# Decoder layer on eight cores: the inverse root mean square of the first attention as one multiply-add and one power on GpSimd

**Trace summary.** The page is one execution under the profiler, slowest core; times in us unless marked ns, Lnnn a source line. Parts: engine busy times, 40 slices in busy tenths (PEclk is TensorE's granted clock), DMA queues, the critical chain, the costliest instruction groups (busy, mean ns, idle before and its releaser), DMA issues.

```text
span 323.9 us, 4363 instructions; the slowest of 8 cores (315.0 to 323.9 us)
## 1 busy us (share of the span) xinstructions
PE 300.6 (93%) x1419; PEld 245.1 (76%) x1419; DVE 280.6 (87%) x415; ACT 238.9 (74%) x440; POOL 98.7 (30%) x127
## 2 busy tenths in 40 slices
PE   6788987979999999999999999999999998699996
PEld 2566766867788787888888888888887875578885
DVE  3499998979889798698897989789899998999993
ACT  4389984957759577796889877777788696768760
POOL 1121078558585585640003213122133000000000
PEclk9979999998888888888888888888899999989999
DMA  6999998595585956869599997878669775869910
GB/s 161 302 353 343 334 318 285 199 298 192 197 292 189 289 189 211 286 221 294 201 298 309 325 350 249 274 272 290 241 218 306 260 230 185 264 233 299 321 53 32
DMA packets 13414, 82.31 MB, mean 254 GB/s; under 512 B 1744, under 2 KB 2256, under 8 KB 3920
## 3 DMA queue, kind: packets, MB, share of 16 engines
q1 hardware_dynamic: 13392, 82.04, 76.7%
HBM read 81.77 MB, written 0.26 MB: 253 GB/s over the span
## 4 chain that ended last, share of the span: by engine, by line
PE 47%; DVE 21%; POOL 17%; issue 7%; DMA 3%; ACT 3%; SPq 1%; POOLq 0%; DVEq 0%; ACTq 0%
DVE w_low L595 11%; PE ps_proj L119 9%; PE ps_proj L121 9%; PE ps_proj L120 9%; POOL ssq L1010 5%; PE ps_turn L1140 5%; POOL ssq L1012 4%; DMA raw<-in_v 3%; POOL ssq L1006 3%; PE ps_out L119 3%; PE ps_out L120 3%; PE ps_out L121 3%; POOL ssq L1008 3%; POOL z L1015 3%; PE ps_score L1241 2%
## 5 line engine op out<-in xcount | busy, mean ns | idle before, releaser
L595 DVE TENSOR_TENSOR w_low<-raw,w_high 128x1024 fp32r<-128x1024 f32 x150 | 184.9, 1268 | 6.1 <-ACT w_high L314 6.0
L314 ACT ACTIVATE w_high<-raw 128x1024 fp32r<-128x1024 f32 x150 | 150.1, 1066 | 9.5 <-DMA raw<-in_v 3.2
L119 PE MATMUL ps_proj<-w_high,xt_high 128*128 128x512 f32 x152 | 66.3, 436 | 4.9 <-DVE w_low L595 3.9
L121 PE MATMUL ps_proj<-w_high,xt_low 128*128 128x512 f32 x152 | 63.6, 418 | 0.0
L120 PE MATMUL ps_proj<-w_low,xt_high 128*128 128x512 f32 x152 | 63.4, 417 | 0.0
L119 PEld LDWEIGHTS ps_proj<-w_high,xt_high 128*128 128x128 f32 x152 | 31.3, 206 | 13.3 <-DVE w_low L595 5.7
L121 PEld LDWEIGHTS ps_proj<-w_high,xt_low 128*128 128x128 f32 x152 | 31.3, 206 | 6.9
L120 PEld LDWEIGHTS ps_proj<-w_low,xt_high 128*128 128x128 f32 x152 | 31.4, 207 | 5.6
L119 PE MATMUL ps_out<-w_high,left_high 128*128 128x512 f32 x76 | 33.2, 437 | 0.0
L1022 POOL TENSOR_TENSOR pos_bar<-pos,bar 128x512 f32<-128x512 f32 x8 | 10.7, 1337 | 69.2 <-DVE prob L729 68.7
L120 PE MATMUL ps_out<-w_low,left_high 128*128 128x512 f32 x76 | 31.5, 414 | 0.0
(11 more groups left out here) (221 smaller groups left out, 498.6 us busy)
## 6 DMA issues: line engine op xcount, KB each, us to landing
raw<-in_gu SPq DMA_DIRECT2D x10, 1024.0 KB, 7.2
raw<-in_q SPq DMA_DIRECT2D x8, 1024.0 KB, 7.7
raw<-in_gate SPq DMA_DIRECT2D x8, 1024.0 KB, 7.3
raw<-in_o SPq DMA_DIRECT2D x8, 1024.0 KB, 6.0
raw<-in_xk SPq DMA_DIRECT2D x8, 1024.0 KB, 6.7
raw<-in_xv SPq DMA_DIRECT2D x8, 1024.0 KB, 6.2
raw<-in_xq SPq DMA_DIRECT2D x8, 1024.0 KB, 7.3
raw<-in_xo SPq DMA_DIRECT2D x8, 1024.0 KB, 7.0
```

The source lines that it names most:

```text
L119: pe.matmul(out, lh, rh, start=first, stop=False)
L121: return pe.matmul(out, ll, rh, start=False, stop=last)
L314: act.activation(w_high[:, c % SPLIT, half(h), :], raw[:, c % RAW, half(h), :], ACT.Copy).then_inc(act_high, 1)
L595: dve.tensor_tensor(w_low[:, c % SPLIT, half(h), :], raw[:, c % RAW, half(h), :], w_high[:, c % SPLIT, half(h), :].bitcast(F32), ALU.subtr ...
```

**Timings so far.**

- time, median of 3 runs: 321.19 us (320.48 to 321.67)
- span of the profiled execution, slowest core: 323.9 us
- spans of the eight cores: 315.0 to 323.9 us
- busy in that span: TensorE, VectorE, ScalarE, GpSimd: 300.6, 280.6, 238.9, 98.7 us
- mean granted TensorE clock on that core: 0.897
- share of the chain that ended last on GpSimd: 17%

**Computes.**

```python
y = (y_intra + y_inter).reshape(B, H, L, D).transpose(0, 2, 1, 3)
rms = jnp.sqrt(jnp.mean(jnp.square(y), axis=-1, keepdims=True) + RMS_EPS)
y = y / rms * gnorm_w
gate = (hidden_states @ Wg.T).reshape(B, L, H, D)
y = y * (gate * jax.nn.sigmoid(gate))
return y.reshape(B, L, H * D) @ Wo.T
```

**Change tried.** The sum of squares of each head goes to GpSimd directly. One `tensor_scalar` makes mean square plus epsilon, and one `tensor_tensor` raises it to the power -0.5, given as a tile of constants. The guess on VectorE, the Newton steps and the separate path of the last group go. ScalarE may overwrite the sums once GpSimd has read them (`pool_mean`) rather than once VectorE has made its guess.

```diff
@@ scalar: square_y
             if g >= 1:
-                act.wait_ge(dve_guess, 4 * g)
+                act.wait_ge(pool_mean, g)
...
-        def last_rms():
-
-            act.wait_ge(act_square, NG)
-            act.activation(ssq[:, 1, :], ssq[:, 0, :], ACT.Sqrt, bias=eps[:, :], scale=1.0 / P).then_inc(act_rms, 1)
@@ vector
-        def guess_rms(g):
-
-            sums, value, shifted, guess, minus = (ssq[:, i, :] for i in range(5))
-            dve.wait_ge(act_square, g + 1)
-            if g >= 1:
-                dve.wait_ge(pool_z, g)
-            dve.tensor_scalar(value, sums, 1.0 / P, EPS, ALU.mult, ALU.add).then_inc(dve_guess, 1)
-            dve.tensor_scalar(minus, sums, -0.5 / P, -0.5 * EPS, ALU.mult, ALU.add).then_inc(dve_guess, 1)
-            dve.wait_ge(dve_guess, 4 * g + 1)
-            dve.tensor_scalar(shifted.bitcast(I32), value.bitcast(I32), 1, None,
-                              ALU.logical_shift_right).then_inc(dve_guess, 1)
-            dve.wait_ge(dve_guess, 4 * g + 3)
-            dve.tensor_scalar(guess.bitcast(I32), shifted.bitcast(I32), -1, RSQRT_MAGIC, ALU.mult,
-                              ALU.add).then_inc(dve_guess, 1)
-
-        def invert_last_rms():
-            dve.wait_ge(act_rms, 1)
-            dve.wait_ge(pool_z, NG - 1)
-            dve.reciprocal(ssq[:, 3, :], ssq[:, 1, :]).then_inc(dve_guess, 1)
@@ gpsimd: normalise_z
-            guess, minus_half, t, three_halves = (ssq[:, i, :] for i in (3, 4, 5, 6))
-            pool.wait_ge(dve_guess, 4 * g + (4 if g < NG - 1 else 1))
+            sums, mean_square, inverse_rms = (ssq[:, i, :] for i in range(3))
+            pool.wait_ge(act_square, g + 1)
             if g == 0:
                 pool.wait_ge(pool_const, 3)
-            for i in range(NEWTON if g < NG - 1 else 0):
-                done = 4 * (NEWTON * g + i)
-                pool.tensor_tensor(t, guess, guess, ALU.mult).then_inc(pool_newton, 1)
-                pool.wait_ge(pool_newton, done + 1)
-                pool.tensor_tensor(t, t, minus_half, ALU.mult).then_inc(pool_newton, 1)
-                pool.wait_ge(pool_newton, done + 2)
-                pool.tensor_tensor(t, t, three_halves, ALU.add).then_inc(pool_newton, 1)
-                pool.wait_ge(pool_newton, done + 3)
-                pool.tensor_tensor(guess, guess, t, ALU.mult).then_inc(pool_newton, 1)
-                pool.wait_ge(pool_newton, done + 4)
+            pool.tensor_scalar(mean_square, sums, 1.0 / P, EPS, ALU.mult, ALU.add).then_inc(pool_mean, 1)
+            pool.wait_ge(pool_mean, g + 1)
+            if g >= 1:
+                pool.wait_ge(pool_z, g)
+            pool.tensor_tensor(inverse_rms, mean_square, minus_half[:, :], ALU.pow).then_inc(pool_rstd, 1)
+            pool.wait_ge(pool_rstd, g + 1)
             pool.wait_ge(dve_z, g + 1)
-            pool.tensor_tensor(heads(z[:, :]), heads(z[:, :]), per_head(guess), ALU.mult).then_inc(pool_z, 1)
+            pool.tensor_tensor(heads(z[:, :]), heads(z[:, :]), per_head(inverse_rms), ALU.mult).then_inc(pool_z, 1)
...
-        pool.memset(ssq[:, 6, :], 1.5).then_inc(pool_const, 1)
+        pool.memset(minus_half[:, :], -0.5).then_inc(pool_const, 1)
```

More of the change, by code:

```diff
@@ L38 @@
 NEG = -1e30
-NEWTON = 3
-RSQRT_MAGIC = 0x5F3759DF
 LN_FLOOR = 1e-37
@@ L170, in build @@
     q_t, gate, decay, prob, square, z = (sb(s, [P, WIDE]) for s in ("q_t", "gate", "decay", "prob", "square", "z"))
-    ssq = sb("ssq", [P, 7, HPG])
+    ssq, minus_half = sb("ssq", [P, 3, HPG]), sb("minus_half", [P, HPG])
     xk_t, xv_tok = sb("xk_t", [P, KV_RING, WIDE]), sb("xv_tok", [P, KV_RING, WIDE])
@@ L211, in build @@
         sem(s) for s in ("act_tanh", "dve_gate", "pe_decay", "act_decay", "pe_score", "dve_prob", "pe_y"))
-    act_square, act_rms, dve_guess, pool_newton, dve_z, pool_z, pe_tz, act_zt, dve_zt = (
-        sem(s) for s in ("act_square", "act_rms", "dve_guess", "pool_newton", "dve_z", "pool_z", "pe_tz", "act_zt", "dve_zt"))
+    act_square, pool_mean, pool_rstd, dve_z, pool_z, pe_tz, act_zt, dve_zt = (
+        sem(s) for s in ("act_square", "pool_mean", "pool_rstd", "dve_z", "pool_z", "pe_tz", "act_zt", "dve_zt"))
     act_ctx, dve_ctx, bar_ready, h_added = sem("act_ctx"), sem("dve_ctx"), sem("bar_ready"), sem("h_added")
@@ L519, in _ @@
         square_y(NG - 1)
-        last_rms()
         store("xk", 0)
@@ L887, in _ @@
                 apply_gate(g - 1)
-                guess_rms(g - 1)
             low_due(position + 1, 1)
@@ L913, in _ @@
         apply_gate(NG - 1)
-        invert_last_rms()
         low_due(position + 1, 1)
```

**After the run.** The edit saved 3.3% of the run time.

The kernel after takes 309.78 us (309.38 to 311.3), the kernel before 320.97 us in the same comparison (320.48 to 321.67). The ratio is 0.9665, with a 95% interval of 0.9642 to 0.9687: 3.4% faster, some 11 us. The prediction said 318.2 us and gave 315.8 us as the lower end.

The account below looks back on a forecast made before the run. TensorE's 6.5 us of waiting for GpSimd's product bounded the gain; less 1.7 and some 0.7 us for TensorE's clock, and perhaps part of the 2.1 us first wait, 3 us was taken: 318.2 us, range 315.8 to 320.5.

Parts of the forecast that it names:

- the wait goes: First attention: TensorE's wait for the product on GpSimd before transposing z, 6.5 us in all over seven times, disappears.
- the power is cheap: GpSimd, first attention: about 2.2 us for the new steps stand for the 7.86 us of the twelve Newton steps.
- The estimate of 1.10 us for each new step: GpSimd, first attention: no row prices the power, so each new step gets a step's longer form, 1.10 us.
- The sum: First attention: from 6.5 us of TensorE waiting, clock costs come off; 4 us gain at best, 2 at worst, 3 taken.
- TensorE as the next limit: First attention: once the wait for z goes, TensorE becomes the limit, at 13.18 us for the first full group.
- The deduction of 2.4 us for the clock: First attention: a denser TensorE pays by its clock, taking back 1.7 us in the first full group, some 0.7 next.
- The term for VectorE: First attention: four VectorE steps named as removed, without a price; VectorE busy 13.65 of 13.69 us before the first wait.
- The rival named in the prediction: First attention: power over 9 us on GpSimd, eight groups each grow half a microsecond or more, 326 us; slower: chance 0.06.

**Why the prediction was wrong.**

**The main cause.** The kernel is 3.4% faster (ratio 0.9665, 0.9642 to 0.9687) because the chain from z over GpSimd back to VectorE no longer sets the time of a group. Before, z went to GpSimd, which needed 7.86 us for twelve small steps before the product; the product held back the transposition on TensorE, that held back the split of the transposed tile, and VectorE's work on the next z stood behind the split. With ten small steps put back on GpSimd, started after z, and nothing else undone, the cores with a mean granted clock of 0.95 or more (called undisturbed here) spanned 316.55 us in the median, against 317.0 us before and 306.05 us after, and a group took 13.40 to 13.67 us in the mean of five, against 13.43 to 13.62 before and 12.20 after. That edit moves the start of the chain and its length together; they weren't tried apart.

**Right: that the wait goes, and that the power is cheap.** The prediction said that z would be ready at least 5.6 us earlier and that TensorE's wait for it would go. From the start of z on VectorE to the product on GpSimd it was 9.1 us before (98.54 to 107.65 us) and is 1.3 us after (93.59 to 94.90), and the wait is gone. The estimate of 1.10 us for each new step met 1.16 us for the multiply-add and 1.02 us for the power. For the power that is luck: 1.10 us was the time of a plain step that is held up by VectorE's `w_low` (the subtraction that makes the low part of a weight tile), and the power took 1.02 us also while VectorE stood idle, in the run with the ten steps put back.

**Wrong: the core from which the wait was read.** The sum began with 6.5 us that TensorE waited for z, read on core 3. On this core the granted clock was 0.81 from 82 us to the end of the first attention, TensorE was busy 13.18 of 13.52 us in such a group, and hardly any wait was left to remove. In the same execution the cores that ran near full clock (1, 6 and 7) show 11.2, 12.4 and 12.5 us for this wait, and cores 2, 3, 4 and 5, at about 0.9 in the mean, 5.1, 6.5, 3.7 and 3.7 us. Yet five groups took 13.44 us each on core 6, at a clock of 0.97, and 13.50 on core 4, at 0.81: nearly the same time at both clocks, which says that TensorE did not set it. Four executions of the kernel before with every core above 0.95 timed 319.6 to 322.5 us, around the median of 321, and their longest spans were 317.6 to 320.6 us. The profiled span of 323.9 us was thus longer than those behind the median, not a little above them as the page before has it, and this could be seen: it already exceeded the timed number, which otherwise lies 1.8 to 3.7 us above the longest span. The base of the sum was a core whose clock and span don't belong to the timed median. The gain of some 11 us lies above 6.5 us and below the 12.4 us of core 6.

**Wrong: TensorE as the next limit.** The prediction gave 13.18 us a group to a denser TensorE. On a core that did run at 0.81 with the short chain (the run with five small steps behind the product) such a group took 12.96 us with TensorE busy throughout, near that number, and five groups took 12.69 us each. Against the 13.43 us of core 3 before, that is some 5 us over seven groups, inside the range of the forecast. On cores at full clock a late group took 12.0 us, with TensorE busy 11.5, and five groups took 12.20 us each. There VectorE was the limit, busy 12.03 of 12.03 us. The deduction of 2.4 us for the clock was wrong too: in four executions of the kernel after, all 32 cores had a mean clock of 0.97 or more. So a full clock gave next to nothing in that stage before, as the chain set the time at either level; after, it decides between 12.20 and 12.69 us a group. What made the clock fall wasn't found.

**The term for VectorE was missing, in both directions.** The prediction named VectorE's four steps of the guess as removed but gave them no price. Put back alone, they made a group 0.48 us longer and the undisturbed spans 3.4 us (309.45 against 306.05). Against this stands a cost that wasn't forecast: GpSimd's wide operations now run beside `w_low` of VectorE, and two of six `w_low` per group last 1.86 and 1.46 us instead of 1.21. That is 0.9 us of the 12.03. When five small steps ahead of the product with z moved it, a `w_low` that started 0.11 us after it lasted 2.02 us and the group took 12.58 us; with the same steps behind the product it took 12.09. The Trainium skill, "SBUF — State Buffer", section "SBUF: two separate sides", says that a GpSimd operation which reads SBUF and a VectorE operation with two SBUF inputs contend for a shared pair of ports, and that the one that starts first holds the pair for its whole instruction while the other waits. The traces agree: the `w_low` of 2.02 us ended 1.09 us after the product did (101.46 against 100.37 us), little less than its own 1.21 us, the operations of VectorE with one input in PSUM kept 0.68 us beside the same GpSimd work, and only `w_low`, with two SBUF inputs, grew.

**The rival named in the prediction** was a power of over 9 us on GpSimd. It took 1.02 us.

**What to carry to other kernels.**

Before a wait is used as the upper bound of a gain, read it on a core whose clock and span belong to the timed median; a lowered TensorE clock hides another engine's wait in its own busy time (6.5 against 12.4 us here, in one execution). If cores at different clocks take the same time for a group, TensorE doesn't set it: look for the loop that does. Then ask which engine is the limit once the loop is gone, at full clock and at the lowered one (here VectorE at 12.20 us and TensorE at 12.69 us). When a GpSimd operation moves in time, see which two-input VectorE operation it now lies beside; here its place cost more than its busy time (12.75 us a group with five more steps ahead of the product, 12.27 with them behind it).

**What the runs showed of the hardware.**

A power of two 128x4 tiles on GpSimd takes 1.01 to 1.03 us in the kernel after, and 1.02 us with VectorE idle (59.19 us, in the run with the ten steps put back), where a multiply of the same shape takes 0.20 us when nothing holds it. Beside a VectorE subtraction of two SBUF tiles (128x1024, 1.21 us) such a step took 1.05 to 1.2 us and, where one subtraction ran, ended 0.05 to 0.07 us after it. A 128x512 operation of GpSimd stretches such a subtraction from 1.21 to as much as 2.02 us. Twelve small GpSimd steps per group did not stretch it at all: it stayed at 1.21 to 1.22 us from 54 us on, on core 3 of the kernel before.
